# Two of the seven second-feed-forward block products, each split again into seven, in 13 stages of a macaron transformer layer

## What was changed

The products A22 and A12 are split again, in 13 of the 15 Strassen-Winograd stages (all but FA of chunk 1 and FB of chunk 0): instead of 2 x 16 matmuls of 512 columns, seven products p1 to p7 of 8 matmuls of 256 columns each. They use two banks in turn: p1, p6, p7 and p4 go on in the same half bank, and between them VectorE adds what has been summed up so far to x. VectorE makes four more sums of quarter blocks of h (128 x 1024) for each split. The order of the seven products changes, S3's product is added to two blocks of x, and the weights of a split come in two loads (1 MB and 0.75 MB), made once from the old ones on GpSimd and through DRAM. The core of the diff:

```diff
+PRODUCTS = ("A11", "S1", "S2", "A22", "S3", "A12", "S4")
+SPLIT = ("A22", "A12")
...
+def in_split(kind, c, name):
+    return name in SPLIT and (kind, c) not in (("FA", 1), ("FB", 0))
...
+            for _n, _name in enumerate(PRODUCTS):
+                ENTRY[_kind, _c, _name] = len(ENTRIES)
+                if in_split(_kind, _c, _name):
+                    ENTRIES += [("D", SPLIT.index(_name)), ("E", SPLIT.index(_name))]
+                else:
+                    ENTRIES.append(("P", _n))
...
-PRODUCTS = ("A11", "S1", "A12", "S2", "S3", "A22", "S4")
-BANK = {"A11": ("A", (0, 2)), "S1": ("Y", (0, 1)), "A12": ("A", (1, 3)), "S2": ("A", (0, 2)),
-        "S3": ("A", (0, 2)), "A22": ("A", (0, 2)), "S4": ("Y", (0, 1))}
-BLOCK = {"A11": (0, 0), "S1": (1, 1), "A12": (0, 0), "S2": (0, 1), "S3": (1, 1), "A22": (1, 0), "S4": (0, 1)}
-OPENS = ("A11", "S1", "A12")
-A_USES, Y_USES = (4, 1, 4, 1), (2, 2)
+BANK = {"A11": ("A", (0, 2)), "S1": ("Y", (0, 1)), "S2": ("A", (0, 2)), "A22": ("A", (1, 3)),
+        "S3": ("A", (0, 2)), "A12": ("A", (1, 3)), "S4": ("Y", (0, 1))}
+BLOCKS2 = {"A11": ((0, 0),), "S1": ((1, 1),), "S2": ((0, 1),), "A22": ((1, 0),),
+           "S3": ((1, 1), (1, 0)), "A12": ((0, 0),), "S4": ((0, 1),)}
+SPLIT_PASS = 2
+OPENS = ("A11", "S1", "A22", "A12")
...
+    def split_of(name):
+        i, j = {"A22": (1, 1), "A12": (0, 1)}[name]
+        if name == "A12":
+            free = [quarter(1, 1, 0, 0), quarter(1, 1, 0, 1), quarter(1, 1, 1, 0)]
+        else:
+            free = [s3[:, 0, 0:8], s3[:, 0, 8:16], s3[:, 1, 0:8]]
+        return {"a11": quarter(i, j, 0, 0), "a12": quarter(i, j, 0, 1), "a21": quarter(i, j, 1, 0),
+                "a22": quarter(i, j, 1, 1), "s1": free[0], "s2": free[1], "s4": free[2],
+                "s3": quarter(i, j, 1, 0)}
...
+            elif what == "D":
+                e.wait_ge(dD[k], 80)
+                e.dma_start(out=big_f8[:, s * 8192:(s + 1) * 8192], in_=w2d[k, :, 0:8192]).then_inc(dW2[n % 3], 16)
+            elif what == "E":
+                e.wait_ge(dD[k], 80)
+                e.dma_start(out=big_f8[:, s * 8192:s * 8192 + 6144], in_=w2d[k, :, 8192:14336]
+                            ).then_inc(dW2[n % 3], 16)
...
+                if in_split(kind, c, name):
+                    u0 = [ring.again(b0) for _ in range(4)][3]
+                    half = ring.again(b1)
+                    u1 = ring.again(b1)
+                    e.wait_ge(full[b1], half)
+                    load_entry(n + 3)
+                    n += 1
+                    if kind == "FA" or name != "S4":
+                        e.wait_ge(full[b0], u0)
+                else:
+                    u0 = ring.again(b0)
+                    u1 = ring.again(b1)
+                    e.wait_ge(full[b1], u1)
+                if kind == "FA" or name not in ("S3", "S4"):
+                    load_entry(n + 3)
...
-                if kind == "FB" and name == "A22":
+                if kind == "FB" and name == "S3":
                     store(tile(0, 1), free, b0, u0)
                     store(tile(1, 1), free, b1, u1)
-                    load_entry(ENTRY[kind, c] + q + 3)
+                    load_entry(n + 3)
...
+        def product2_split(kind, c, name):
+            ring, free, full, ps = {"A": (A, freeA, fullA, pA), "Y": (Y, freeY, fullY, pY)}[BANK[name][0]]
+            br, bw = BANK[name][1]
+            n = ENTRY[kind, c, name]
+            m2 = state["ff2"] - SPLIT_PASS
+            made, at = v_i, 4 * (len(SPLIT) * m2 + SPLIT.index(name))
+            lhs = split_of(name)
+            steps2 = (("p1", "a11", br, 0, 0), ("p2", "a12", bw, 0, 1), ("p6", "s2", br, 0, 2),
+                      ("p5", "s1", bw, 1, 3), ("p7", "s3", br, 0, 4), ("p3", "s4", bw, 1, 5),
+                      ("p4", "a22", br, 0, 6))
+            need = {"p6": 2, "p7": 4, "p3": 3}
+            for what, side, b, half, m in steps2:
+                if m == 0 or m == 4:
+                    k = n + m // 4
+                    e.wait_ge(dW2[k % 3], 16 * (k // 3 + 1))
+                if what != "p5":
+                    u = ring.again(b)
+                    if u > 1:
+                        e.wait_ge(free[b], u - 1)
+                if what in need:
+                    e.wait_ge(made, at + need[what])
+                r = (n + m // 4) % 3
+                for fc in range(8):
+                    mm = e.matmul(ps[b][:, half * 256:(half + 1) * 256], lhs[side][:, fc, :], W2D_(r, m % 4, fc),
+                                  start=(fc == 0 and what in ("p1", "p2")), stop=(fc == 7),
+                                  skip_group_check=True)
+                if what != "p2":
+                    mm.then_inc(full[b], 1)
...
+            def add_split(name):
+                ring, free, full, ps = {"A": (A, freeA, fullA, pA), "Y": (Y, freeY, fullY, pY)}[BANK[name][0]]
+                br, bw = BANK[name][1]
+                (i, k), = BLOCKS2[name]
+                t0, t1, q = tile(0, i), tile(1, i), 2 * k
+                for b, lo, hi, t, q0, q1 in (
+                        (br, 0, 256, t0, q, q + 1), (br, 0, 256, t0, q + 1, q + 2),
+                        (bw, 256, 512, t1, q + 1, q + 2), (br, 0, 256, t1, q + 1, q + 2),
+                        (bw, 0, 512, t0, q, q + 2), (br, 0, 256, t1, q, q + 1)):
+                    u = ring.again(b)
+                    e.wait_ge(full[b], u)
+                    into(t, q0, q1, ps[b][:, lo:hi], free, b, u, True)
...
+            def s4(pair):
+                e.tensor_tensor(A_(0, 0, pair), A_(0, 1, pair), A_(0, 0, pair), ALU.subtract).then_inc(v_s, 1)
...
+            def inner(name, *which):
+                if not in_split(kind, c, name):
+                    return
+                at = m1 + 4 * SPLIT.index(name)
+                v = split_of(name)
+                for w in which:
+                    if w == "s1":
+                        e.tensor_tensor(v["s1"], v["a21"], v["a22"], ALU.add).then_inc(v_i, 1)
+                    elif w == "s2":
+                        e.wait_ge(v_i, at + 1)
+                        e.tensor_tensor(v["s2"], v["s1"], v["a11"], ALU.subtract).then_inc(v_i, 1)
+                    elif w == "s4":
+                        e.wait_ge(v_i, at + 2)
+                        e.tensor_tensor(v["s4"], v["a12"], v["s2"], ALU.subtract).then_inc(v_i, 1)
+                    else:
+                        e.tensor_tensor(v["s3"], v["a11"], v["a21"], ALU.subtract).then_inc(v_i, 1)
...
-            for pair in range(2):
-                add("S1", pair)
+            add("S1", 0)
+            e.wait_ge(v_s, m0 + 5)
+            inner("A22", "s1", "s2")
+            add("S1", 1)
+            e.wait_ge(v_s, m0 + 6)
+            inner("A22", "s4", "s3")
+            add("S2", 0)
+            s4(0)
             if kind == "FA":
                 operand_sums("FB", c - 1)
             elif c + 1 < NU:
                 key_tiles(c + 1)
-            for pair in range(2):
-                add("A12", pair)
-                e.wait_ge(v_s, m0 + 5 + pair)
-                e.tensor_tensor(A_(0, 1, pair), A_(0, 1, pair), A_(0, 0, pair), ALU.subtract).then_inc(v_s, 1)
-            for pair in range(2):
-                add("S2", pair)
-            for pair in range(2):
-                add("S3", pair)
-            for pair in range(2):
-                add("A22", pair)
-            for pair in range(2):
-                add("S4", pair)
-            for pair in range(2):
-                for i in range(2):
-                    state["y_of"][c, tile(pair, i)] = [last[pair, i, 0], last[pair, i, 1]]
+            add("S2", 1)
+            added("A22")
+            s4(1)
+            inner("A12", "s1", "s2", "s4")
+            e.wait_ge(v_s, m0 + 8)
+            inner("A12", "s3")
+            for name in ("S3", "A12", "S4"):
+                added(name)
...
+        def split_weights(b0, u0):
...
+                for t, x0, x1, need in ((t1, b12, b11, 0), (t3, b22, b12, 0), (t2, b22, t1, 2), (t4, b21, t2, 6)):
+                    for hf in range(2):
...
+                        e.tensor_tensor(t[:, f], x0[:, f], x1[:, f], ALU.subtract, saturate=False).then_inc(g_d, 1)
```

More of the change, by code:

```diff
@@ L45 @@
         ENTRY[_kind, _c] = len(ENTRIES)
-        ENTRIES += [("V", 0), ("V", 1)] if _kind == "AT" else [("P", _n) for _n in range(7)]
+        if _kind == "AT":
+            ENTRIES += [("V", 0), ("V", 1)]
+        else:
[5 more added lines that the diff above has]
+                    ENTRIES.append(("P", _n))
 STEPS = (
@@ L68, with uses @@
 DVE_SUMS = (3, 7, 11, 14)
-PRODUCTS = ("A11", "S1", "A12", "S2", "S3", "A22", "S4")
-BANK = {"A11": ("A", (0, 2)), "S1": ("Y", (0, 1)), "A12": ("A", (1, 3)), "S2": ("A", (0, 2)),
-        "S3": ("A", (0, 2)), "A22": ("A", (0, 2)), "S4": ("Y", (0, 1))}
-BLOCK = {"A11": (0, 0), "S1": (1, 1), "A12": (0, 0), "S2": (0, 1), "S3": (1, 1), "A22": (1, 0), "S4": (0, 1)}
-OPENS = ("A11", "S1", "A12")
-A_USES, Y_USES = (4, 1, 4, 1), (2, 2)
```

(150 more changed lines are left out.)

## The program it belongs to

```python
def ffn(x, W1, b1, W2, b2):
    Wq1, Wq2 = quantize(W1), quantize(W2)           # -1, 0, 1; W1 4096x1024, W2 1024x4096
    h = relu(einsum('bsd,fd->bsf', x, Wq1) + b1)
    return einsum('bsf,df->bsd', h, Wq2) + b2
x = x + 0.5 * ffn(layernorm(x), ...)
x = x + attention(layernorm(x), w_q, w_k, w_v)      # causal, one head of 1024
x = x + 0.5 * ffn(layernorm(x), ...)
```

## Where the time went without the edit

| | us |
|---|---|
| median of 3 runs (lowest to highest) | 2223.05 (2220.61 to 2466.13) |
| profiled execution, its own time | 2221.55 |
| its span, slowest core (all cores) | 2220.0 (2205.3 to 2220.0) |
| PE busy | 2116.7 (95%) |
| DVE busy | 1299.3 (59%) |
| ACT busy | 649.9 (29%) |
| POOL busy | 224.7 (10%) |
| PE share of the chain that ended last | 88% |
| granted clock of the cores | 0.996 to 0.998 |

### One profiled run, no edit

The page is one execution under the profiler, slowest core; times in us unless marked ns, Lnnn a source line. Parts: engine busy times, 40 slices in busy tenths (PEclk is TensorE's granted clock), DMA queues, the critical chain, the costliest instruction groups (busy, mean ns, idle before and its releaser), DMA issues.

```text
span 2220.0 us, 40359 instructions; the slowest of 8 cores (2205.3 to 2220.0 us)
## 1 busy us (share of the span) xinstructions
PE 2116.7 (95%) x13666; PEld 1306.7 (59%) x13666; DVE 1299.3 (59%) x2086; ACT 649.9 (29%) x1481; POOL 224.7 (10%) x108
## 2 busy tenths in 40 slices
PE   0899899999999999999999999999999999999999
PEld 0444475746675475844758457664858458574484
DVE  2687764747755565645656467565756467473453
ACT  5872240403231241402314033222404024130240
POOL 2006710002000110001100021001100011000100
PEclk9999999999999999999999999999999999999999
DMA  9999576765656545663355646555555725563133
GB/s 318 317 191 267 163 198 175 163 198 140 179 162 177 178 113 174 163 200 114 105 174 168 204 143 176 172 171 173 160 165 167 230 82 151 184 174 133 39 101 114
DMA packets 181029, 376.09 MB, mean 169 GB/s; under 512 B 16800, under 2 KB 121376, under 8 KB 160544
## 3 DMA queue, kind: packets, MB, share of 16 engines
q1 hardware_dynamic: 179440, 364.97, 55.2%
q0 software_dynamic: 528, 6.29, 2.1%
q10 hardware_dynamic: 864, 2.24, 0.4%
HBM read 325.21 MB, written 56.62 MB: 172 GB/s over the span
## 4 chain that ended last, share of the span: by engine, by line
PE 88%; DMA 5%; DVE 2%; issue 1%; SPq 1%; ACT 1%; DVEq 0%; ACTq 0%
PE pA L899 23%; PE pA L814 22%; PE pY L899 9%; PE pY L814 9%; PE pA L930 5%; PE pA L916 5%; PE pY L946 4%; PE pY L980 3%; PE pA L980 2%; PE pA L790 2%; DMA big<-w1t 1%; PE pA L773 1%; PE pA L866 1%; DMA rg<-w1b 1%; SPq L512 1%
## 5 line engine op out<-in xcount | busy, mean ns | idle before, releaser
L899 PE MATMUL pA<-big,hb 128*128 128x512 fp8e4 x2400 | 525.5, 379 | 0.0
L1490 ACT ACTIVATE s<-pA,b_sb 128x256 f32<-128x256 f32 x720 | 301.6, 470 | 672.9 <-PE pA L814 667.6
L899 PEld LDWEIGHTS pA<-big,hb 128*128 128x128 bf16 x2400 | 234.6, 98 | 277.2 <-issue 0.5
L1221 DVE TENSOR_TENSOR hb<-pY,s 128x512 bf16<-128x512 f32 x240 | 165.3, 689 | 196.7 <-ACT s L1490 88.0
L814 PE MATMUL pA<-rg 128*128 128x256 f16 x1920 | 232.8, 273 | 8.1 <-DMA rg<-w1q 5.0
L814 PEld LDWEIGHTS pA<-rg 128*128 128x128 fp8e4 x1920 | 185.9, 98 | 38.8 <-issue 12.6
L814 PE MATMUL pA<-big,rg 128*128 128x256 f16 x1536 | 180.2, 272 | 6.9 <-DMA rg<-w1b 4.1
L1607 POOL TENSOR_TENSOR big<-big,b2h 128x1024 f32<-128x1024 f32 x32 | 75.5, 2362 | 941.4 <-DVE xm L1065 930.8
L814 PEld LDWEIGHTS pA<-big,rg 128*128 128x128 fp8e4 x1536 | 149.0, 98 | 29.6 <-issue 10.9
L1436 ACT ACTIVATE lnv<-mv,eps_t 128x1 f32<-128x1 f32 x96 | 28.2, 294 | 468.0 <-DVE mv L1040 468.0
L814 PE MATMUL pA<-xa,rg 128*128 128x256 f16 x1344 | 158.8, 274 | 5.5 <-DMA xa<-lnx 3.1
(11 more groups left out here) (142 smaller groups left out, 2406.2 us busy)
## 6 DMA issues: line engine op xcount, KB each, us to landing
big<-w2s SPq DMA_DIRECT2D x105, 1024.0 KB, 5.7
rg<-w1b SPq DMA_DIRECT2D x360, 128.0 KB, 3.6
rg<-w1q SPq DMA_DIRECT2D x120, 384.0 KB, 3.9
big<-w2t SPq DMA_DIRECT2D x16, 1024.0 KB, 10.5
rg<-w1q SPq DMA_DIRECT2D x120, 128.0 KB, 2.6
lnx<-ym SPq DMA_DIRECT2D x56, 256.0 KB, 2.2
big<-wv_d SPq DMA_DIRECT2D x14, 1024.0 KB, 6.4
big<-w1t SPq DMA_DIRECT2D x12, 1024.0 KB, 26.0
```

Source lines behind the costliest of these rows:

```text
L899: m = e.matmul(ps[b][:], lhs[:, fc, :], W2S_(n % 3, fc), start=(fc == 0 and name in OPENS), stop=(fc == 15), skip_group_check=True)
L1221: e.tensor_tensor(h, ps[b][:].rearrange("p (s t) -> p s t", s=2), extra, ALU.add).then_inc(free[b], 1)
L1490: m = e.activation(dst[:, s], pA[b][:, s * 256:(s + 1) * 256], func, bias=b1_sb[:, fc:fc + 1])
```

## Expected

TensorE was taken to bound the kernel where the change acts. The splits save 21 us and waits give back about 29 at most, perhaps 20: near no change, 2226 us, between 2208 and 2246.

## Measured

Change in run time: +2.2%.

The changed kernel is slower by about 2%: 2271.10 us (median of 4 runs, 2268.94 to 2274.08) against 2223.52 us for the kernel before, a ratio of 1.0219 with a 95% interval of 1.0199 to 1.0239. Some runs of any of these kernels take longer at a lower granted clock, whatever the kernel, so the ratios leave them out, and where a median holds such a run the ratio counts.

A forecast was written before the change was run, and what follows sets the result against it.

The forecast's parts named there:

- the wait for the weights of S4: In FB, S4's weights load only after S3, behind two stores: 1 to 2.5 us in 7 stages, 12 us.
- What the splits save: In the second feed-forward, seven small products take 6.1 us in place of 6.9; 26 splits save 21 us.
- What the hand-overs and VectorE's queue give back: In FA and FB, split products wait for VectorE's sums and adds: 17 us.
- the operand sums ahead of A22 in FA: VectorE's four sums before A22 delay p6 by 1.4 us in 6 FA stages, 9 us.
- the key copies in FB: In FB the key copies are shorter, so the delay there is perhaps 0.4 us each, 2 us.
- S3's doubled adds: They delay the first small add of A12 by some 0.2 us: 3 us.
- the small hand-overs: Small waits within a split between p6, p7 and p4 may add 3 us.
- The strongest way to the other side: Four hand-overs in each split cost 0.5 us each: 52 us on top, about 2278; chance of slower by over 2%: 0.06.

## Afterwards

### Why the prediction was wrong

The prediction was 2226 us, between 2208 and 2246, near no change; measured were 2271.1. Two steps failed: the wait for the weights of S4, the last block product, was put at 12 us and cost 27 in FB, and the making of the splits' weights on GpSimd was put at nothing and cost 21. FA and FB are the feed-forwards before and after the attention, and p1 to p7 the seven products of a split.

The main cause is two costs beside the splits. First, in the seven FB stages with splits S4's weights come too late. The two extra loads of a stage use up the slots ahead of S4, so its load can only go out when the product three loads ahead, S3, is done, and there it stands behind two stores that wait for VectorE. TensorE waited 18.7 us in all, and S4 then ran partly at 1.2 GHz, which took 8.2 more: 27 us. With that load put ahead of the stores alone the kernel took 2247.6 us, and the seven FB stages fell from 315.3 to 294.6 us (291.2 in the kernel before). Second, the one-time preparation of the splits' weights on GpSimd lengthens the stretch of the attention of chunk 1 and the FA behind it by 21 us, from 108.8 to 129.7. With no product split at all and the preparation kept the stretch took 129.0 us; with the preparation taken from GpSimd, and S4's load ahead of the stores, it took 112.5 and the kernel 2229.4 us, 1.0044 of the kernel before on the same chip.

Point by point:

- **What the splits save.** The prediction took seven times eight matmuls of 256 columns at 0.87 us for 6.1 us, 0.8 less than the plain product. That held: where nothing waits, eight of them take 0.87 us. 21 us over 26 splits is the gain before any wait.
- **What the hand-overs and VectorE's queue give back.** The prediction put 17 us on this (9 for the operand sums ahead of A22 in FA, though its 1.4 us in six stages are 8.4; 2 for the key copies in FB; 3 for S3's doubled adds; 3 for the small hand-overs). The sum was about right: without S4's wait and slow matmuls the seven FB stages are 2.7 us shorter than before, and the six FA stages 0.5 longer, so some 2 to 3 of the 21 us are left. The parts were not the same, which is luck in part. As means over the eight cores, p6, due two products after p1, starts 0.95 us late in an A22 split of FA (6 us in all) and 0.19 in one of FB (1 us; in 48 of 56 it does not wait at all). Behind S3's adds it starts 0.47 us late in every A12 split, 6 us in place of 3. The other hand-overs cost 0.19 us a split, 5 us in place of 3.
- **S4's weights.** The mechanism was named and its place was right, but the term was 12 us, 1 to 2.5 in each stage, and it measured 27. The prediction had the load issued 1.4 us after S3's end, landing 5.7 us later or rather more, and due 6.3 us after S3's end. As medians over the seven stages and eight cores, with S3's end taken where the next product starts, it was issued 2.1 us after, landed 7.1 us later and was due 6.9 after, and the wait was 2.6 us. That such a wait would also cost clock had no term at all. This step failed in size. Put ahead of the stores the load was issued 0.25 us after S3's end and still took 7.0 us to land, where in the FA stages, which have no such stores, it landed in 5.4 and S4 never waited; what lengthens the landing in FB was not taken apart.
- **The preparation.** The prediction has no term for it; the work on GpSimd was passed over. This step was missing, and it measured 21 us. The trace of before had the price of a piece: such a subtraction takes 2.16 us on GpSimd, so 16 of them occupy it for some 35 us (32.9 measured) in the middle of an attention whose VectorE work is on TensorE's path. How the 21 us divide between these subtractions and GpSimd's DMA issues is not shown: with the subtractions left out the stretch was 10.4 us shorter, but that kernel had two loads of its own for GpSimd to wait for, 21.8 us together.
- **The strongest way to the other side** was given as 2278 us, by four hand-overs of 0.5 us in each split. The time came out near it by luck, as these hand-overs cost far less.

How a GpSimd instruction lengthens a VectorE one can be read in the rows. The normalisation of 128x1024, 0.81 us before, took 8.61 us while GpSimd's subtractions ran one behind the other, and ended when that chain had a gap of 0.14 us. The statistics at 507.25 took 0.65 us beside the same chain, as ever. The Trainium skill, "SBUF — State Buffer", section "Who interferes with whom", says that VectorE and GpSimd share one pair of ports: a VectorE instruction in a two-port mode and GpSimd lock each other out of it for a whole instruction, one with two SBUF inputs contends with a GpSimd instruction that reads SBUF, and one with a single SBUF input outside those modes does not contend. The trace agrees: the sums of two SBUF tiles (1.94 and 2.30 in place of 0.69 us) and the scalings (8.61 in place of 0.81, and 7.58 in place of 0.29) were held up, the statistics (0.65) and the transposes (1.25) were not. That the scalings ran in a two-port mode no row shows.

What stays open: the 9 us (6 to 14 by the interval) by which the kernel with S4's load ahead of the stores and nothing prepared on GpSimd is still slower than before. Its stages give 2.3 of them to FB, where S4 still waited 5.2 us in all, and 3.7 to the stretch.

### What to carry to other kernels

Where a product is cut into pieces with weights of their own, go through the ring of weight slots again load by load: at which instruction does each slot come free, what stands ahead of the load in its queue, and when is it due? Preparing something "once" on an idle engine is not free if that engine shares something with one whose results TensorE needs within microseconds; look for the place where the other engine has slack, or do it at the start. And a wait on TensorE of some microseconds is priced with the matmuls behind it: here 18.7 us of waits cost 8.2 us more. When a part is taken out to price it, see that what stands in for it gives the same engine nothing new to wait for.

### What the runs showed of the hardware that was not expected

A VectorE instruction could lose several turns in a row to GpSimd instructions that followed each other closely. The normalisation that started at 497.30 ended at 505.91, across four whole subtractions of about 2.0 us each; a scaling that takes 0.29 us elsewhere lasted 7.58 beside four additions of b2; and with the subtractions left out a sum of 0.69 us lasted 9.60 beside such a block of four, which took 9.23. It was not always so: the sum of two tiles that started at 537.81, beside the second chain of subtractions, ended after 2.30 us, while the chain's last subtraction, begun at 539.53 with no gap before it, was still running and lasted 2.46 us. On the slowest core S4's waits of 2.9 to 4.0 us were followed by S4 products of 8.6 to 10.0 us in place of 7.07, those of 2.0 and 2.45 us were not; but over the cores the wait's length alone does not decide it, as 3.48 us on one core cost nothing behind it and 2.07 us on another gave an S4 of 8.75. With only the load put ahead of the stores the waits were at most 2.1 us, and no S4 was stretched on the eight cores; with the subtractions left out as well, one of 56 was (8.75 us, behind a wait of 2.31).
